# Epsilon and the row norms in two-input form on VectorE, in a two-layer attention kernel

### What does this kernel compute?

```python
def _layernorm(x, g, b):
    mu = jnp.mean(x, axis=-1, keepdims=True)
    var = jnp.mean(jnp.square(x - mu), axis=-1, keepdims=True)
    return (x - mu) * jax.lax.rsqrt(var + EPS) * g + b
...
out = _layernorm(att + tgt, sa_g, sa_b)        # A
out = _layernorm(att + out, ca_g, ca_b)        # C
out = _layernorm(ff + out, ff_g, ff_b)         # F
...
xq = layer_norm(x, qn_w, qn_b)                 # Q
ctx = layer_norm(context, cn_w, cn_b)          # K
...
h = layer_norm(x, n2_w, n2_b)                  # N
```

### What was edited?

Two places of VectorE's program. Epsilon is added to the variance of every norm with a `scalar_tensor_tensor`, whose second operation takes the larger of the sum and the old variance (epsilon is positive, so the sum). The rows of the context (K, two tiles a batch) and of the last queries (Q) are centred and scaled with a `scalar_tensor_tensor` whose second input is the inverse root, broadcast over the row. The order of the tasks and all waits are the same.

```diff
                 settled()
-                dve.tensor_scalar(mean_var[name][:, :, 1], mean_var[name][:, :, 1], EPS, None, ALU.add)\
-                    .then_inc(variance_ready[name], 1)
+
+                variance = mean_var[name][:, :, 1]
+                dve.scalar_tensor_tensor(out=variance, in0=variance, scalar=EPS, in1=variance, op0=ALU.add,
+                                         op1=ALU.max).then_inc(variance_ready[name], 1)
...
                     for t in range(tiles[k]):
-                        last = dve.tensor_scalar(normed[name][:, t, :], rows_of(name)(t), mean_var[name][:, t, 0:1],
-                                                 rstd[name][:, t:t + 1], ALU.subtract, ALU.mult)
+                        last = dve.scalar_tensor_tensor(out=normed[name][:, t, :], in0=rows_of(name)(t),
+                                                        scalar=mean_var[name][:, t, 0:1],
+                                                        in1=rstd[name][:, t:t + 1].broadcast_to([P, D]),
+                                                        op0=ALU.subtract, op1=ALU.mult)
```

### What does the profiler show before the change?

How to read it: one execution, slowest core, us unless ns; L and a number is a source line. 1 busy time by engine, 2 the same in 40 slices (tenths; PEclk the granted TensorE clock), 3 DMA queues, 4 the chain that set the end, 5 groups by cost and what they waited for, 6 DMA issues and landing times.

```text
span 98.8 us, 2843 instructions; the slowest of 8 cores (97.6 to 98.8 us)
## 1 busy us (share of the span) xinstructions
PE 90.8 (92%) x986; PEld 67.8 (69%) x986; DVE 68.3 (69%) x323; ACT 66.0 (67%) x153; POOL 40.7 (41%) x84
## 2 busy tenths in 40 slices
PE   5999999999995989999999999999967989999980
PEld 1544644778684968878888887678755777787780
DVE  5214850978999999999687898779782878632601
ACT  6110373686988997978899873468955398777450
POOL 2002500534999999914245444420261324800200
PEclk9999999999999999999999999999999999999999
DMA  2798899999930000000000000000000000000000
GB/s 42 210 246 184 276 393 298 276 279 325 310 134 26 0 3 0 10 3 0 7 0 0 0 7 0 0 0 7 3 0 0 7 0 0 0 0 7 0 27 27
DMA packets 5903, 7.67 MB, mean 78 GB/s; under 512 B 1025, under 2 KB 4737, under 8 KB 5890
## 3 DMA queue, kind: packets, MB, share of 16 engines
q1 hardware_dynamic: 5890, 7.49, 25.8%
HBM read 7.36 MB, written 0.13 MB: 76 GB/s over the span
## 4 chain that ended last, share of the span: by engine, by line
PE 77%; DVE 11%; issue 4%; ACT 4%; POOL 1%; DVEq 0%
PE turn_bank L437 18%; PE score_bank L419 13%; PE pool_bank L454 8%; DVE shifted L614 6%; PE pool_bank L487 4%; PE pool_bank L397 3%; PE pool_bank L565 3%; PE pool_bank L542 3%; PE score_bank L411 2%; PE turn_bank L571 2%; PE score_bank L560 2%; PE pool_bank L560 2%; PE pool_bank L478 2%; PE pool_bank L475 2%; PE score_bank L454 2%
## 5 line engine op out<-in xcount | busy, mean ns | idle before, releaser
L809 ACT ACTIVATE probsT<-turn_bank 128x512 f32<-128x512 f32 x48 | 27.4, 592 | 3.5 <-PE turn_bank L437 3.0
L437 PE MATMUL turn_bank<-pack_values,shifted 128*128 128x128 f32 x192 | 27.4, 276 | 0.3 <-issue 0.2
L437 PEld LDWEIGHTS turn_bank<-pack_values,shifted 128*128 128x128 f32 x192 | 21.5, 141 | 3.5 <-ACT probsT L809 1.6
L614 DVE CUSTOM_DVE_ANT_0 shifted<-score_bank,bias_a 128x256 f32<-128x256 f32 x32 | 11.5, 418 | 5.4 <-PE score_bank L419 5.4
L899 POOL TENSOR_SCALAR shifted<-shifted,neg_max_A 128x256 f32<-128x256 f32 x16 | 7.5, 479 | 16.1 <-DVE neg_max_A L614 16.1
L614 DVE CUSTOM_DVE_ANT_0 shifted<-score_bank,mask_L 128x256 f32<-128x256 f32 x32 | 11.6, 420 | 1.8 <-PE score_bank L419 1.8
L614 DVE CUSTOM_DVE_ANT_0 shifted<-score_bank,bias_c 128x256 f32<-128x256 f32 x32 | 11.6, 416 | 1.1 <-PE score_bank L419 1.1
L899 POOL TENSOR_SCALAR shifted<-shifted,neg_max_L 128x256 f32<-128x256 f32 x15 | 7.1, 478 | 10.1 <-DVE neg_max_L L614 10.1
L818 ACT ACTIVATE shifted<-shifted,neg_max_C 128x256 f32<-128x256 f32 x18 | 8.3, 507 | 1.7 <-DVE neg_max_C L614 1.5
L899 POOL TENSOR_SCALAR shifted<-shifted,neg_max_C 128x256 f32<-128x256 f32 x14 | 6.6, 480 | 6.4 <-DVE neg_max_C L614 6.4
L818 ACT ACTIVATE shifted<-shifted,neg_max_A 128x256 f32<-128x256 f32 x16 | 7.5, 502 | 2.5 <-DVE neg_max_A L614 2.4
(11 more groups left out here) (210 smaller groups left out, 177.3 us busy)
## 6 DMA issues: line engine op xcount, KB each, us to landing
bias_a<-in_bias_self SPq DMA_DIRECT2D x8, 256.0 KB, 7.1
bias_c<-in_bias_cross SPq DMA_DIRECT2D x4, 512.0 KB, 9.5
pack_last<-in_pack_last SPq DMA_DIRECT2D x1, 576.0 KB, 11.2
pack_ff<-in_pack_ff SPq DMA_DIRECT2D x1, 512.0 KB, 12.0
pack_cross<-in_pack_cross SPq DMA_DIRECT2D x1, 320.0 KB, 7.5
pack_start<-in_pack_start SPq DMA_DIRECT2D x1, 271.5 KB, 2.8
c_tok<-in_c SPq DMA_DIRECT2D x2, 128.0 KB, 10.8
pack_query<-in_pack_query SPq DMA_DIRECT2D x1, 256.0 KB, 10.6
```

Of the source, the lines that this page charges most:

```text
L437: last = pe.transpose(out[:, at:at + P], shifted[:, u % N_SHIFTED, n, kt * P:(kt + 1) * P], identity)
L614: dve.tensor_tensor_reduce(out=shifted[:, u % N_SHIFTED, n, :], in0=score_bank[g][:, n * S:(n + 1) * S], in1=mask[job][:] if layer == "L" ...
L809: act.activation(probsT[:, half % N_PROBS, j, :, :, :].rearrange("p n t q -> p (n t q)"), turn_bank[u % T_BANKS][:], ACT.Exp).then_inc(exp ...
```

### How long did it take before?

| | |
|---|---|
| time, median of 2 runs | 100.33 us (100.28 to 100.37) |
| the profiled execution, its own time | 100.6 us |
| its span, slowest core (all cores) | 98.8 us (97.6 to 98.8) |
| TensorE matmul busy | 90.8 us (92%), x986 |
| VectorE busy | 68.3 us (69%), x323 |
| ScalarE busy | 66.0 us (67%), x153 |
| GpSimd busy | 40.7 us (41%), x84 |
| GpSimd's mask additions (L919), x8 | 9.2 us, mean 1171 ns |
| chain that ended last, by engine | PE 77%, DVE 11%, issue 4%, ACT 4%, POOL 1% |
| granted TensorE clock, mean | 1.000 (one core 0.998) |

### What did the forecast say?

TensorE bounds the second half almost alone; from 23 to 36 us the chain runs through VectorE. First stall 0.7 us, second 0.1, norms 0, less 0.2: 0.6 us off 100.33, so 99.7 us, range 99.1 to 100.4.

### Faster or slower?

Slower: a run takes 1.2% more time than it did.

| | before | after |
|---|---|---|
| time, median | 100.72 us (10 runs) | 101.92 us (11 runs) |
| ratio of after to before | | 1.0121, 95% interval 1.0087 to 1.0155 |
| profiled execution, its own time | 100.6 us | 102.04 us |
| span, slowest core (all cores) | 98.8 us (97.6 to 98.8) | 100.2 us (98.6 to 100.2) |

The account below looks back on a forecast made before the run.

Parts of the forecast that it names:

- The context's epsilon: Epsilon addition on the context rows' variance on VectorE: 914 ns against 154 ns elsewhere, read as held until GpSimd's operation ends.
- The two-input form isn't held: Context's epsilon additions on VectorE: in two-input form they wait for no GpSimd operation, each saving about 0.76 us.
- The first stall's 0.7 us: First context epsilon, on the chain ahead of eight maxima per half: TensorE's next scores, at 30.81 us, come about 0.7 us earlier.
- The norms save 0.3 us of VectorE's time: Norms of context and last queries, 421 ns against 342 ns: the context's four save 0.3 us while TensorE limits, nothing at the end.
- The other epsilons stay at 154 ns: Epsilon additions other than the context's, on VectorE: they already cost 154 ns and stay so.
- The strongest way to the other side: Two-input form makes GpSimd wait or is held just as long; mask additions, shifts and TensorE's turns come later: 100.8 us.

### Why was the prediction wrong?

The main cause of the 1.2% is a hold that didn't exist before, on an instruction that the change leaves alone. The centring of the rows of the first self-attention norm (A0) on VectorE, which reads two tensors in SBUF, is held while GpSimd adds a mask to the bias: 1.34 us in place of 0.34, on every core. One program showed what that is worth: with A's epsilon scalar again in the changed kernel, seven cores still had the hold and one had not, and from A0's aggregation (the last step of its statistics ahead of epsilon) to the end of the core's span a held core took 63.78 us and the free one 62.97 us: 0.8 us. With both forms kept but a half-microsecond shift put ahead of the mask additions in GpSimd's list, the centring took 0.34 us on seven cores and the ratio fell from 1.0121 to 1.0046 (1.0019 to 1.0072). What the same swap gives the kernel before wasn't run.

The record doesn't resolve what tips the centring into the hold. In the kernel before, the centring was recorded 0.10 to 0.13 us ahead of the addition and was not held. A0's epsilon in two-input form alone (0.22 us for 0.15) made the loss, 1.0105 (1.0045 to 1.0165), though on the slowest core of the profiled execution epsilon itself was held too, for 1.06 us; with its second input in PSUM it lasted 154 or 155 ns, and the centring, recorded 0.10 or 0.11 us ahead, was still held, 1.0076 (1.0042 to 1.0111). So a held epsilon isn't needed. It was a race between the centring and the addition, and its outcome shows in both: where the centring ran free just ahead of the addition, the addition took 1.24 to 1.26 us, and where the centring was held for it, 1.16 or 1.17 us. Why it went the other way in each kernel isn't shown.

Point by point:

- *The context's epsilon, a scalar operation on 128x2, is held until a GpSimd operation ends.* Right. It took 914 ns in the mean before and 904 after, and ends with a mask addition; split into scalar operations on one element each it took 0.22 us for both, with the additions running beside it. The Trainium skill, "SBUF — State Buffer", section "Who interferes with whom", says that a VectorE instruction in a 2-port performance mode contends with GpSimd, and one with two inputs from SBUF with a GpSimd instruction that reads SBUF, and that the one that comes second is blocked until the other is done. The held epsilons (0.86 to 0.97 us, ending with an addition) agree with it, though no trace here shows the mode of an instruction; the centring that waited 2.95 us, past more than one GpSimd instruction, goes beyond it.
- *The two-input form isn't held, so each of the context's two epsilons saves 0.76 us.* This step failed, and carried the sum: it was taken from nothing in the rows. The two-input form is held like the scalar one, 904 ns for 914, and none of the 0.76 us apiece came back.
- *The first stall's 0.7 us reaches the next scores and, less 0.2, the end.* Mis-sized, and overtaken. With the context epsilons really freed, as two scalar operations on 128x1 each, the next scores came 0.4 us earlier and the ones behind them 0.6 us, and the kernel ended at 1.0187 (1.0146 to 1.0227), because its centring came at a worse moment and took 2.95 us. Time that VectorE gains here changes what it meets on GpSimd. What the 0.6 us would be worth with the centring free wasn't run.
- *The norms save 0.3 us of VectorE's time and give nothing at the end.* Right for the end, wrong for the saving. Alone they gave 1.0007 (0.9983 to 1.0031), with 0.15 us more per core from 36 us on in the trace. The context's four took 398 ns in the mean for 421, so 0.1 us saved, and 450 where they were changed alone.
- *The other epsilons stay at 154 ns.* Nearly right for most (159 or 160 ns), wrong for two. A0's took 0.21 to 0.23 us, and that of the first last-query norm (Q0) 0.42 us on four of eight cores. The cores with Q0's hold took 63.90 to 64.08 us from A0's aggregation to the end, the others 63.81 to 63.87.
- *The strongest way to the other side.* The prediction's way to a loss was that the two-input form makes GpSimd wait or is held just as long, with an end at 100.8 us through later mask additions. Held just as long came true. GpSimd's additions weren't later (0.38 to 0.41 us behind the aggregation, 0.39 to 0.42 before); the loss went through VectorE's own next instruction.

As a sum for a core: 62.8 us from A0's aggregation to the end before, 0.8 for the held centring, some 0.15 for the norms, up to 0.2 where Q0's epsilon is held, makes 63.75 to 63.95, where 63.81 to 64.08 were measured.

Open: with A's epsilon scalar again, only the form of the context's epsilon differed ahead of the centring, and the additions came 0.38 to 0.39 us behind the aggregation on the held cores and 0.40 us on the free one. In the kernel before they came 0.39 us behind it on three cores and the centring was free, so this figure doesn't settle who goes first, and how the two-input form moved it wasn't shown. Nor was it shown why a waiting instruction gets in at some of the borders between GpSimd's operations and is passed over at others.

### What carries over to other kernels?

Before a VectorE instruction is rewritten, look at what GpSimd runs beside it and beside the next few instructions, and count the inputs that come from SBUF: operations with two of them could wait here for a whole GpSimd operation, and so could a scalar one on 128x2, while a scalar one on 128x1 never did. A free instruction that is recorded 0.1 us ahead of a long GpSimd operation was here a loss of 1% waiting for any slip; try a short operation there. And a stall's length is no gain by itself: what the engine meets when it comes earlier has to be read from the other engine's timeline.

### What did the runs show that was not expected?

- A waiting VectorE instruction doesn't always get in when GpSimd's operation ends. In the changed kernel the centring got in after one addition (1.34 us); in the kernel with split context epsilons it was passed over at least at two borders, the one ahead of the first addition and the one between the two, and took 2.94 to 2.97 us on the eight cores.
- The recorded order of starts isn't the order that decides. The held centring is recorded 0.03 or 0.04 us ahead of the addition after the change and 0.09 or 0.10 us ahead with A's epsilon scalar again, where at 0.11 us it was free. But across kernels no such limit holds: it was free at 0.10 us on two cores of the kernel before and held at 0.11 us on three cores with the second input in PSUM. The length of the first addition tells the order (1.24 to 1.26 us where it came second, 1.16 or 1.17 where it came first), the starts don't.
- With its second input in PSUM the two-input epsilon takes 154 or 155 ns beside a running GpSimd shift, with it in SBUF 0.21 to 0.23 us.
